# One more wait ahead of a ring-held product on GpSimd, in a Mamba block with eight experts

**Profile.** One profiled execution on the slowest core, in us unless ns is written; L12 is line 12 of the kernel. 1 busy time (PEld: TensorE's weight loads), 2 busy tenths in 40 slices (PEclk: granted clock), 3 DMA queues, 4 the chain that ended last, 5 costly groups with the idle time before them and its releaser, 6 DMA issues.

```text
span 1348.1 us, 15427 instructions
## 1 busy us (share of the span) xinstructions
PE 947.6 (70%) x4396; PEld 643.9 (48%) x4396; DVE 1147.5 (85%) x1205; ACT 869.8 (65%) x1254; POOL 956.8 (71%) x421
## 2 busy tenths in 40 slices
PE   7556737677866876678676877668775787666756
PEld 4245434445544553446445555445534564444534
DVE  1698898999989998998989899898889989999812
ACT  3583736668585874859576684858658595855422
POOL 0886786866888767966878677877679768887300
PEclk9766858699787988689786888779887897877869
DMA  3444444344344424434344344434244443445100
GB/s 134 135 112 105 131 117 104 104 115 119 116 106 116 132 76 136 116 117 125 100 106 119 116 116 118 112 101 127 70 146 116 115 118 110 117 117 134 46 2 8
DMA packets 78441, 145.96 MB, mean 108 GB/s; under 512 B 8880, under 2 KB 8880, under 8 KB 78256
## 3 DMA queue, kind: packets, MB, share of 16 engines
q1 hardware_dynamic: 78384, 145.34, 39.6%
HBM read 142.16 MB, written 3.15 MB: 108 GB/s over the span
## 4 chain that ended last, share of the span: by engine, by line
PE 29%; DVE 26%; ACT 22%; issue 20%; POOL 1%; DVEq 1%; DMA 1%; ACTq 0%; SPq 0%; POOLq 0%
DVE hc L782 12%; DVE state L774 8%; PE bank L410 7%; ACT decay L597 6%; PE bank L339 6%; PE yT L376 5%; PE bank L416 3%; ACT L597 3%; DVE acc L852 2%; PE bank L391 2%; PE bank L354 2%; PE bank L347 1%; ACT g L642 1%; ACT L547 1%; ACT sp_e L573 1%
## 5 line engine op out<-in xcount | busy, mean ns | idle before, releaser
L972 POOL TENSOR_TENSOR drive<-du,b_sb 128x1024 f32<-128x1024 f32 x256 | 772.6, 3024 | 190.0 <-DVE state L774 185.9
L774 DVE TENSOR_TENSOR_SCAN state<-decay,drive 128x1024 f32<-128x1024 f32 x256 | 585.4, 2287 | 62.7 <-ACT decay L597 26.1
L597 ACT ACTIVATE decay<-delta,amat 128x510 f32<-128x510 f32 x512 | 330.1, 680 | 186.9 <-DVE state L774 185.6
L782 DVE TENSOR_TENSOR hc<-state,c_sb 128x1024 f32<-128x1024 f32 x256 | 400.1, 1563 | 28.7 <-PE yT L376 28.7
L376 PE MATMUL yT<-wt,hc 128*128 128x128 f32 x2048 | 317.3, 315 | 131.9 <-DVE hc L782 131.8
L376 PEld LDWEIGHTS yT<-wt,hc 128*128 128x128 f32 x2048 | 280.3, 164 | 199.2 <-DVE hc L782 161.8
L410 PE MATMUL bank<-h2T,wt 128*128 128x512 f32 x256 | 175.4, 795 | 64.1 <-DVE acc L852 48.6
L416 PE MATMUL bank<-wt,g 128*128 128x128 f32 x1024 | 144.1, 304 | 64.4 <-ACT g L646 39.0
L416 PEld LDWEIGHTS bank<-wt,g 128*128 128x128 f32 x1024 | 137.3, 216 | 92.3 <-issue 42.9
L339 PE MATMUL bank<-hT,wconv 128*128 128x512 f32 x256 | 130.9, 669 | 6.5 <-ACT y L605 5.0
L410 PEld LDWEIGHTS bank<-h2T,wt 128*128 128x128 f32 x256 | 51.6, 240 | 113.1 <-DVE acc L852 54.2
(11 more groups left out here) (103 smaller groups left out, 898.3 us busy)
## 6 DMA issues: line engine op xcount, KB each, us to landing
b_sb<-bc_rows SPq DMA_DIRECT2D x256, 256.0 KB, 4.3
c_sb<-bc_rows SPq DMA_DIRECT2D x256, 256.0 KB, 3.6
wt<-wpack SPq DMA_DIRECT2D x1, 2304.0 KB, 12.0
x_in<-x_l SPq DMA_DIRECT2D x8, 256.0 KB, 6.2
x<-x_l SPq DMA_DIRECT2D x8, 256.0 KB, 2.7
out_l<-acc SPq DMA_DIRECT2D x8, 256.0 KB, 3.3
bc_rows<-xdbl SPq DMA_DIRECT2D x16, 64.0 KB, 2.6
wt<-wpack SPq DMA_DIRECT2D x1, 966.0 KB, 6.8
```

What stands on the lines that cost most here:

```text
L597: nc.scalar.activation(seqs(decay, r)[:, k, :, here], delta[:, d, k, :].rearrange("p (b t) -> p b t", b=CB)[:, :, here], ACT.Exp, scale=am ...
L774: nc.vector.tensor_tensor_scan(state[:, n % SB, :][:, rng], decay[:, n % DRING, :][:, rng], drive[:, r, :][:, rng], 0.0, ALU.mult, ALU.add ...
L782: nc.vector.tensor_tensor(hc[:, n % HB].rearrange("p k (b t) -> p k b t", b=CB), seqs(state, n % SB), c_sb[:, n % CRING, :].rearrange("p ( ...
L972: nc.gpsimd.tensor_tensor(seqs(drive, r), du[:, d].rearrange("p k (b t) -> p k b t", b=CB), b_sb[:, r, :].rearrange("p (b t) -> p b t", b= ...
```

**Timings so far.**

| | us |
|---|---|
| median of 3 runs (lowest, highest) | 1349.41 (1343.89, 1353.62) |
| the profiled execution, its own time | 1349.91 |
| its span in the profile | 1348.1 |
| VectorE busy | 1147.5 (85%) |
| GpSimd busy | 956.8 (71%) |
| TensorE busy, matmuls | 947.6 (70%) |
| ScalarE busy | 869.8 (65%) |

**Reference program.**

```python
# for each direction (forward; backward on the flipped sequence), d_inner 256, d_state 16
u = silu(conv4(in_proj(h)) + convB)
dt, B, C = split(u @ xpW.T)
delta = softplus(dt @ dtW.T + dtB)
def step(h, ins):
    dA = exp(d_t[:, :, None] * A)
    h = h * dA + (d_t * u_t)[:, :, None] * B_t[:, None, :]
    y_t = einsum('bdn,bn->bd', h, C_t)
y = (ys + u * Dp) * silu(z);  out = y @ outW.T
# block
x = x + ga * 0.5 * (out_fwd + out_bwd)
x = x + gb * sum_over_top2(w_e * (gelu(t @ w1[e]) @ w2[e])),  t = layernorm(x) * (1 + cb) + sb
```

**Modification.** The drive of a step that is held back by its ring place waits, besides the scan t-4, for `hc_done >= t - RING`. In VectorE's order this is product(t-5), the instruction that comes right after scan(t-4), or after the gate where there is one between them. In the first iteration the wait begins with step 5; in all others it is there at each step.

```diff
                 if head >= RING:
                     pool.wait_ge(scan_done, t - RING + 1)
+                if head > RING:
+                    pool.wait_ge(hc_done, t - RING)
                 nc.gpsimd.tensor_tensor(seqs(drive, r), du[:, d]...
...
             def iteration(i, first=False, after=True, before=True, ends=True):
                 for s in range(NSTEP):
-                    drive_step(NSTEP * i + s, 2 * i + s // NS, s // NS, s % NS, s if first else RING)
+                    drive_step(NSTEP * i + s, 2 * i + s // NS, s // NS, s % NS, s if first else RING + 1)
```

**Forecast.** VectorE, 85% busy, was taken to bound the kernel. About 6 us lost in tight steps and a norm operation, less 3 us for the gate and luck, gave plus 3 us: 1352 us, range 1330 to 1372.

**Outcome.** Change in run time: +0.61%.

| | before | after |
|---|---|---|
| median us (lowest, highest), 8 runs each | 1349.16 (1343.89, 1355.79) | 1358.55 (1355.11, 1381.06) |
| span of the profiled execution, us | 1348.1 | 1356.8 |
| VectorE / GpSimd busy, us | 1147.5 / 956.8 | 1132.2 / 823.1 |
| products of 1.23 to 1.4 us / longer than 1.4 us | 12 / 68 | 110 / 47 |

The ratio is 1.0061, with a 95% interval of 1.0031 to 1.0091: the change makes the kernel 0.6% slower. (The run of 1381.06 us, with a mean granted clock of 0.73 where the others had 0.81 to 0.82, is left out of the ratio.) The last table row is counted from the 256 `hc` rows of the timeline. In what follows "drive" is GpSimd's instruction of a step, "product" is VectorE's multiplication by the row of C (`hc`), and drive t or product t are those of step t.

A forecast was written before the change was run, and what follows sets the result against it.

The forecast's parts named there:

- Drives and products exclude each other: Where a drive and a product meet, a drive takes up to 3.25 us instead of 2.35; meetings cost VectorE some 93 us.
- GpSimd gets back over 100 us, none of it on the path: About 0.9 us of stall goes in each of some 150 drives; they are made three steps ahead, so no path gain.
- The gate's 10 us are given back at the wait for TensorE: At the forward gate the product's 1.27 us hold goes, ten over eight chunks; a later TensorE wait takes nearly all back.
- Closely packed steps lose 0.1 us, half of it absorbed: In some ten tight steps a chunk the next product loses about 0.1 us, half absorbed by a wait: 0.5 us a chunk.
- 0.2 us for a small norm operation: A small norm operation behind a drive loses 0.2 us a chunk; with the tight steps about 6 us over eight chunks.
- The other blocked products stay, and shift by luck, 3 us off: Most held products stand behind drives GpSimd issues late; these stay and shift by luck; 3 us off for gate and luck.

**Why the prediction came true, and which terms were mis-sized.**

The forecast was 1352 us and no change beyond 1%; it came to 1358.55 us, 0.61% slower, inside the range given. The direction of the sum (slightly slower) was right; its size was 3 us against about 8 by the ratio. That the time lies in the range is in part luck: the range of 1330 to 1372 us is wide against the change, and the place that the loss hangs on was in none of the terms.

In a step GpSimd makes a "drive", VectorE runs a scan over it and then a "product" (line `hc`); a chunk is 32 steps. A drive may start when the scan four steps back has read its ring place; the change makes it wait for the product behind that scan too.

**The main cause.** The added wait makes a drive start after the product instead of standing blocked behind it. It then ends 2.49 us after the product, where it ended 2.22 us after it. That costs time where VectorE's next instruction with two SBUF inputs meets the later end and nothing else absorbs it, and this is so in one place above all: in steps 8 to 11 of each chunk GpSimd also makes the softplus parts, so that its instructions and VectorE's products queue up one behind the other, and the chain ends at `gap`, a small operation of the routing that does not finish before the drive of step 15, which runs beside it, has. With the change this drive ends 20.82 us after the scan of step 8 instead of 20.32, and the scan of step 12 comes 0.5 us later. The loss comes from four drives of 32, those freed by the scans of steps 8 to 11: with the change undone at these four alone the kernel took 1351.12 us, ratio 0.9999 (0.9982 to 1.0017) to the kernel before, and with the wait kept only at 13 drives outside the closely packed steps it took 1352.88 us, ratio 0.9999 (0.9977 to 1.0021). With the wait only where product and scan follow closely, three of these four among them, it took 1358.25 us, ratio 1.0058 (1.0014 to 1.0101). This is shown. Directly these steps lengthen by 0.5 us a chunk, 4 us over eight chunks by estimate. That the other half of the loss follows from them is shown by the run that undoes them; how it comes about is only read from one execution of each kernel. There it stands in steps 12 to 16 and around the forward gate, and goes with TensorE's granted clock.

**Drives and products exclude each other** (right). A drive beside a product took 3.25 us and alone 2.35 us; after the change the drives' mean is 2.43 us. The Trainium skill, "SBUF — State Buffer", section "Who interferes with whom", says that a VectorE instruction with two SBUF inputs contends with a GpSimd instruction that reads SBUF for a port pair which works as an exclusive lock, that the order of issue decides who blocks, and that a VectorE instruction with at most one SBUF input, outside the 2-port perf modes, does not contend. The traces agree: a product issued 0.13 us behind `delta`, a GpSimd part of the softplus, took 3.29 us; one issued 0.14 us ahead of it took 1.27 us, and `delta` then 3.33 us instead of 2.34. The gate, which reads one input from PSUM, took 1.20 us with a drive beside it.

**GpSimd gets back over 100 us, none of it on the path** (right). Its busy time fell from 956.8 to 823.1 us. The scans waited for a drive 10.0 us in one place, before and after.

**The gate's 10 us are given back at the wait for TensorE** (right for this kernel). The product behind the forward gate fell from 2.47 to 1.21 us, the wait for TensorE four steps later grew from 2.20 to 3.23 us, and the product there came 18.69 us after the gate instead of 18.71. With the wait at the gates alone the kernel took 1347.69 us, ratio 0.9978 (0.9939 to 1.0018). The reasoning left out that TensorE's work there has several lengths: where the granted clock was 0.98 or more, some 1.2 us a chunk was really gained, and this kernel never had that clock in its second to seventh chunk.

**Closely packed steps lose 0.1 us, half of it absorbed** (mechanism right, size too large). There are about ten such steps in a chunk, as forecast: products of 1.23 to 1.4 us rose from 12 to 110. But most of them lost 0.06 to 0.07 us. The forecast had a product end 1.2 us after the drive that it meets; in its own rows it ended 1.07 us after it (596.97 against 595.90 us), and after the change 1.08 us (608.51 against 607.43), so that meeting the drive's last 0.18 us costs 0.06. And more than half is absorbed: steps 5 to 7 took 13.54 us in the third to seventh chunk of both kernels.

**0.2 us for a small norm operation** (mis-sized, and one was missed). The norm operation lost 0.3 us, which the wait for TensorE one step later swallowed: steps 1 to 4 did not get longer. The small operation that counts was another, `gap`, the first two-input one of the routing, which took 1.23 us instead of 0.72; this 0.5 us is the whole of the direct loss. The estimate did not go through the small operations of steps 8 to 16 at all, though the timeline before showed `gap` at 0.72 us with a drive beside it.

**The other blocked products stay, and shift by luck, 3 us off** (right that they shift, wrong in sign). The product of 3.29 us in step 11 fell to 1.27 us in the third to seventh chunk, about 2 us each, as its race with `delta` went the other way. It brought nothing: the router's result waits for TensorE, 2.11 us instead of 0.31, and `delta` and the drive behind it, which now follow the product, end 0.5 us later. Steps 12 to 16 cost 1.98 us more over six chunks and the steps behind the gate 2.43 us, against 2.21 us gained in steps 5 to 7; the sum had none of them.

**Left open.** Whether the changed kernel meets the lower clock at its gate more often in every execution was not tried; two profiled kernels with the long steps 8 to 11 did, this one and the one with the wait only where product and scan follow closely. A kernel with the same number of waits but none of their effect, on the product one step older, took 1352.96 us, ratio 1.0018 (0.9978 to 1.0058), with a trace like that of before and two chunks at a clock of 0.80 and 0.81; so the added instruction was not shown to cost anything, and the single runs of one kernel spread by up to 13.5 us. The kernel with the wait at the gates, the expert sums and step 11 took 1356.09 us, ratio 1.0041 (1.0002 to 1.0081), of which 0.28 us a chunk at `gap` accounts for some 2 us, by estimate; where the rest comes from stays open.

**What to carry to other kernels.**

Keeping two engines from blocking each other is worth only what the engine on the path loses: here the wait freed GpSimd of 134 us of stall and VectorE of 15 us of busy time, and the kernel became 0.6% slower. Before adding such a wait, look at what comes next on the bounding engine when the later start ends, small operations included; here an instruction that was already issued and blocked ended 2.22 us behind the product, and one that was woken by it 2.49 us. Put the wait only where nothing meets the later end, and count a gain as real only when the next wait for a third engine does not grow by as much.

**What the runs showed of the hardware that was not expected.**

- A blocked GpSimd instruction ended 2.22 us after the product that held it, one that waited for that product's semaphore 2.49 us after it, though it ran 2.35 us both alone and behind the semaphore.
- A VectorE operation on four columns of 128 partitions took 0.14 to 0.17 us alone and up to 2.3 us behind a GpSimd drive; it ended within 0.03 us of the drive's end.
- The changed kernel is nearly periodic: three chunks in a row took 156.98, 157.01 and 156.99 us, with a granted clock of 0.91 around the gate in each, and the kernel with the wait only where product and scan follow closely took 157.02, 156.99 and 157.00 us; before they took 155.92, 156.56 and 156.83 us, with 0.91, 0.93 and 0.93. Steps 17 to 21 took 20.85 to 25.5 us in the second to seventh chunk of the profiled kernels, and a difference of 3 us in one chunk is as large as the direct cost of the change in six.
